# All stages of a software-pipelined conv, Mamba and expert kernel get other slots in its cycle of 32

### Which function is being tuned?

```python
# conv: 32 paths, 64 -> 4 (1x1) -> 4 (3x3) -> 64 (1x1), batch norm and relu after each
x = relu(sum over paths of relu(bn3(relu(bn2(conv3x3(relu(bn1(x @ W1)))))  @ W3)) + x)
t = tokens of x                                  # 8 x 3136 x 64
n = layernorm(layernorm(t)); per direction d:
  u, z = split(n @ in_proj); u = silu(causal_conv4(u))            # 128 wide
  dt = softplus(u @ x_proj[dt] @ dt_proj + bias); B, C = u @ x_proj[B, C]
  h[t] = exp(dt * A) * h[t-1] + dt * B * u       # 128 x 16 states
  y = (sum over states of h * C + u * D) * silu(z) @ out_proj
t = t + y_fwd + y_bwd + layernorm(t)
logits = layernorm(t) @ Wr + br; top 2 of 8 experts, weights renormalised
t = t + sum over the two of weight * (gelu(layernorm(t) * g + b) @ W1 + b1) @ W2 + b2)
```

### What was edited?

Only the tables change. AHEAD goes from 6 groups to 4. The dt scratch is read back earlier (spread0 to spread3 at -10, -8, -4 and -1, before at -5, -2, -2 and 1). The third layer goes into slots 0 to 10 of its chunk, before 0 to 13, and the transposes that sum its paths (FOLD_AT) are bunched otherwise; the fetch of the 3x3 layer's slab goes to -19, before -11. The put transfers of the split activations go to slots before the splits that feed them. The experts' norm starts at -6, before 1, and most other stages move by one to eight slots. Images 0 of the convolution (A_FIRST) and 7 of the experts (E_LAST) keep their tables.

```diff
--- before.py
+++ after.py
@@ -44,31 +44,27 @@
 XW = CH + 6
 ORDER = [4 * p + 2 * (i % 2) + i // 2 for p in range(EX // 2) for i in range(4)]
 RH = 6
-AHEAD = 6
+AHEAD = 4
 
 
 A_ORD = (0, 6, 1, 5, 2, 4, 3)
 F_ORD = (0, 1, 6, 5, 2, 4, 3)
 E_ORD = {"mid": (3, 4, 6, 0, 1, 5, 2), "late": (3, 4, 6, 0, 1, 5, 2), "last": (3, 4, 2, 5, 1, 6, 0)}
-CONV = {"mid": [32 * q - 152 for q in range(NCH)],
-        "first": [-187, -171, -155, -139, 1, 15, 32]}
-ROWS_IN = {"mid": [-188, -178, -166, -146, -114, -82, -50],
-           "first": [-229, -226, -222, -221, -217, -213, -211]}
-TOKENS = {"mid": [32 * q + 160 for q in range(NCH)],
-          "late": [160, 192, 224, 256, 288, 320, 352],
-          "last": [144, 160, 176, 192, 208, 224, 240]}
+CONV = {"mid": [32 * q - 152 for q in range(NCH)], "first": [-187, -171, -155, -139, 1, 15, 32]}
+ROWS_IN = {"mid": [-188, -178, -166, -146, -114, -82, -50], "first": [-229, -226, -222, -221, -217, -213, -211]}
+TOKENS = {"mid": [32 * q + 160 for q in range(NCH)], "late": [32 * q + 160 for q in range(NCH)], "last": [144, 160, 176, 192, 208, 224, 240]}
 LAST = NB * STEPS
 END = NB * G
-STEP_AT = {'fetch_xw': -27, 'x': -20, 'silu_u': -20, 'dt': -17, 'soft_in': -17, 'bb': -12, 'copy_bb': -11, 'cc': -10, 'copy_cc': -9, 'z': -5, 'soft_le': -17, 'soft_ym': -17, 'soft_log': -15, 'soft_dt': -14, 'part0': -14, 'part1': -12, 'part2': -3, 'put_dt': -10, 'spread0': -5, 'spread1': -2, 'spread2': -2, 'spread3': 1, 'skip': 8, 'gather0': 9, 'gather1': 13, 'gather2': 15, 'gather3': 19, 'gate': 19, 'out_proj': 21, 'add_out': 21}
+STEP_AT = {'fetch_xw': -22, 'x': -20, 'silu_u': -20, 'dt': -18, 'soft_in': -17, 'bb': -11, 'copy_bb': -11, 'cc': -9, 'copy_cc': -8, 'z': -5, 'soft_le': -19, 'soft_ym': -17, 'soft_log': -15, 'soft_dt': -14, 'part0': -14, 'part1': -11, 'part2': -4, 'put_dt': -10, 'spread0': -10, 'spread1': -8, 'spread2': -4, 'spread3': -1, 'skip': 8, 'gather0': 9, 'gather1': 12, 'gather2': 14, 'gather3': 20, 'gate': 19, 'out_proj': 22, 'add_out': 21}
 UP_AT = (0, 0, 1, 1, 2, 2, 3, 3, 8, 8, 9, 9, 10, 10, 11, 11)
-DOWN_AT = (5, 7, 12, 15)
-PAIR_AT = (3, 7, 12, 14)
-THIRD_AT = (0, 0, 1, 2, 2, 3, 5, 5, 6, 7, 7, 10, 10, 11, 12, 13)
-FOLD_AT = (3, 5, 6, 8, 9, 11, 14, 14, 14)
-A_AT = {'cut': -11, 'second': -11, 'put0': -9, 'rem1': -9, 'split1': -7, 'put1': -6, 'rem2': -8, 'split2': -6, 'put2': -4, 'arrange': -1, 'x_in': 12, 'paths': 15, 'mean': 16, 'square': 18, 'var': 18, 'power': 18, 'scaled': 21, 'normed': 22, 'norm_T': 25, 'keep_xn': 26}
-F_AT = {'fetch': 1, 'x_T': 3, 'paths_in': 5, 'rows': 8}
+DOWN_AT = (4, 7, 12, 15)
+PAIR_AT = (4, 6, 12, 13)
+THIRD_AT = (0, 0, 1, 2, 2, 3, 3, 4, 5, 6, 6, 7, 7, 8, 9, 10)
+FOLD_AT = (6, 6, 7, 7, 9, 11, 11, 11, 13)
+A_AT = {'cut': -19, 'second': -12, 'put0': -9, 'rem1': -13, 'split1': -8, 'put1': -14, 'rem2': -9, 'split2': -6, 'put2': -12, 'arrange': -8, 'x_in': 10, 'paths': 15, 'mean': 16, 'square': 18, 'var': 16, 'power': 14, 'scaled': 17, 'normed': 18, 'norm_T': 25, 'keep_xn': 29}
+F_AT = {'fetch': -7, 'x_T': 5, 'paths_in': 7, 'rows': 7}
 A_FIRST = {'cut': -22, 'second': -18, 'put0': -16, 'rem1': -16, 'split1': -14, 'put1': -10, 'rem2': -12, 'split2': -9, 'put2': -5, 'arrange': -1, 'x_in': 8, 'paths': 16, 'mean': 17, 'square': 20, 'var': 22, 'power': 23, 'scaled': 27, 'normed': 29, 'norm_T': 32, 'keep_xn': 32}
-E_AT = {'mean': 1, 'square': 2, 'var': 2, 'power': 4, 'normed': 4, 'tokens_T': 9, 'logits': 10, 'compare': 12, 'places': 13, 'lead': 13, 'ask': 16, 'weigh': 19, 'share': 19, 'weights': 21, 'weight_parts': 21, 'parts': 25, 'fold': 49, 'out': 53}
+E_AT = {'mean': -6, 'square': 1, 'var': 0, 'power': 0, 'normed': 2, 'tokens_T': 8, 'logits': 9, 'compare': 8, 'places': 11, 'lead': 11, 'ask': 18, 'weigh': 20, 'share': 22, 'weights': 20, 'weight_parts': 21, 'parts': 27, 'fold': 48, 'out': 50}
 E_LAST = {'mean': 1, 'square': 2, 'var': 2, 'power': 4, 'normed': 4, 'tokens_T': 9, 'logits': 10, 'compare': 12, 'places': 13, 'lead': 13, 'ask': 16, 'weigh': 19, 'share': 19, 'weights': 21, 'weight_parts': 21, 'parts': 25, 'fold': 49, 'out': 53}
 EXPERTS = 24
 def chunk_of(k):
```

### Where does the old version spend its time?

The page is one execution under the profiler, slowest core; times in us unless marked ns, Lnnn a source line. Parts: engine busy times, 40 slices in busy tenths (PEclk is TensorE's granted clock), DMA queues, the critical chain, the costliest instruction groups (busy, mean ns, idle before and its releaser), DMA issues.

```text
span 4682.6 us, 69811 instructions
## 1 busy us (share of the span) xinstructions
PE 4196.8 (90%) x21206; PEld 1770.6 (38%) x21206; DVE 3816.2 (81%) x5673; ACT 3309.7 (71%) x5382; POOL 3928.5 (84%) x5162
## 2 busy tenths in 40 slices
PE   3578889999999999999999999999999999998897
PEld 1233334343434343434343433343433343333332
DVE  2288888888889898888888988888888888888782
ACT  1455566877777777777777777777777777776675
POOL 1378888889888989898988898989898989898882
PEclk9799899999999999999999999999999999999998
DMA  3456665666656666666666666565666666655430
GB/s 81 108 129 159 156 148 133 148 142 144 138 134 152 144 143 138 144 143 145 139 141 143 146 137 148 134 153 137 147 138 144 143 142 141 137 121 118 99 79 5
DMA packets 255529, 623.06 MB, mean 133 GB/s; under 512 B 105268, under 2 KB 170676, under 8 KB 255028
## 3 DMA queue, kind: packets, MB, share of 16 engines
q1 hardware_dynamic: 255156, 618.60, 57.5%
HBM read 540.85 MB, written 77.65 MB: 132 GB/s over the span
## 4 chain that ended last, share of the span: by engine, by line
PE 42%; DVE 16%; POOL 15%; issue 12%; DMA 6%; ACT 6%; SPq 0%; DVEq 0%; POOLq 0%; ACTq 0%
PE ps L679 10%; PE ps L743 8%; DVE hs L1014 6%; POOL hc L1169 6%; DVE ps L1004 5%; DMA dtb<-dt_scratch 4%; PE ps L692 4%; PE ps L814 3%; PE ps L720 3%; ACT hg L893 2%; PE ps L803 2%; PE ps L737 1%; POOL h L1209 1%; PE ps L727 1%; DVE acc L1036 1%
## 5 line engine op out<-in xcount | busy, mean ns | idle before, releaser
L1169 POOL TENSOR_TENSOR hc<-hs,cb 128x448 f32<-128x448 f32 x1792 | 2030.5, 1140 | 397.6 <-PE ps L692 210.0
L1014 DVE TENSOR_TENSOR_SCAN hs<-dtb,state,ps 128x448 f32<-128x448 f32 x1536 | 1754.3, 1142 | 88.3 <-DVE ps L1004 3.4
L1004 DVE TENSOR_TENSOR ps<-ps,bb 128x448 f32<-128x448 f32 x1792 | 1101.2, 615 | 483.9 <-PE ps L679 479.0
L851 ACT ACTIVATE dtb<-dtb,decay 128x448 f32<-128x448 f32 x1792 | 1094.2, 660 | 139.9 <-DMA dtb<-dt_scratch 137.9
L679 PE MATMUL ps<-dux,pick 128*128 128x448 bf16 x3584 | 1030.1, 369 | 40.9 <-DVE hs L1014 33.5
L893 ACT ACTIVATE hg<-ps,be 128x448 f32<-128x448 f32 x896 | 524.5, 632 | 409.4 <-PE ps L743 409.2
L679 PE MATMUL ps<-duz,pick 128*128 128x448 bf16 x1792 | 639.0, 357 | 0.0
L743 PE MATMUL ps<-xn,we 64*128 64x448 f32 x1792 | 574.1, 594 | 8.7 <-ACT hg L893 5.3
L679 PEld LDWEIGHTS ps<-dux,pick 128*128 128x128 bf16 x3584 | 289.9, 100 | 710.0 <-issue 445.2
L692 PE MATMUL ps<-hc,gather 128*32 128x448 f32 x3584 | 440.3, 560 | 0.0
L882 ACT ACTIVATE rz<-ps,bnb 128x448 f32<-128x448 f32 x448 | 281.2, 628 | 224.0 <-PE ps L727 223.8
(11 more groups left out here) (173 smaller groups left out, 6106.7 us busy)
## 6 DMA issues: line engine op xcount, KB each, us to landing
dtb<-dt_scratch SPq DMA_DIRECT2D x448, 896.0 KB, 6.6
slab<-h_scratch SPq DMA_DIRECT2D x168, 290.0 KB, 8.1
dt_scratch<-sp SPq DMA_DIRECT2D x112, 224.0 KB, 1.9
h_scratch<-h2p SPq DMA_DIRECT2D x168, 112.0 KB
h<-h_scratch SPq DMA_DIRECT2D x56, 336.0 KB, 4.3
h_scratch<-h1s SPq DMA_DIRECT2D x56, 232.0 KB, 2.2
xw<-xn_scratch SPq DMA_DIRECT2D x112, 112.8 KB, 2.8
xw<-xn_scratch SPq DMA_DIRECT2D x112, 112.5 KB, 3.9
```

The lines of the kernel that those rows point to most:

```text
L851: A.activation(a, a, ACT.Exp, scale=decay[k % 2][:, i:i + 1]).then_inc(a_ok, 1)
L1004: V.tensor_tensor(bank, bank, bb[:, k % 2, :], ALU.mult).then_inc(bu_ok, 1)
L1014: V.tensor_tensor_scan(rev(hs[:, n % RH, :], d), rev(dtb[i // 4][:, i % 4, :], d), rev(bank, d), state[:, d, i:i + 1] if k % STEPS >= 2 el ...
L1169: P_.tensor_tensor(hc[:, n % 8, :], hs[:, n % RH, :], cb[:, k % 2, :], ALU.mult).then_inc(hc_ok, 1)
```

### How fast was the old version?

| | |
|---|---|
| median of 3 runs | 4679.52 us |
| profiled execution, its own time | 4684.43 us |
| its span | 4682.6 us |
| TensorE (matmul) busy | 4196.8 us (90%) |
| GpSimd busy | 3928.5 us (84%) |
| VectorE busy | 3816.2 us (81%) |
| ScalarE busy | 3309.7 us (71%) |
| mean granted TensorE clock | 0.970 |

### What did the forecast say?

TensorE sets the pace, so only its idling could be won, at most 255 us. Gains of 1.7 us less 0.8 us charged, net 0.9 us in 56 cycles, gave 50 us, so 4630 us, range 4545 to 4725.

### Faster or slower?

The edit cost 14.9% of the run time.

The changed kernel takes 5371.19 us (5363.16 to 5380.41), against 4678.99 us for the kernel before in the same rounds: a ratio of 1.1485, with an interval from 1.145 to 1.152. That is 692 us slower; 4630 us was forecast.

A forecast was written before the change was run, and what follows sets the result against it.

The forecast's parts named there:

- the cost of what comes in: Crowded slot 14 of each 32-slot cycle: TensorE's lead absorbs most, VectorE can run dry; charged 0.8 us a cycle.
- That the change can win only what TensorE idles: Bound: no instruction added or removed, TensorE idles 4.6 us a cycle, so at most 255 us over 56 cycles.
- The gains that were named: Two waits in each cycle, ScalarE's for dt and TensorE's for the experts' last addition, go: together 1.7 us a cycle.
- ScalarE's wait for the read-back of dt: 75.7 us in the steady stretch, 1.9 us a cycle, should go; half counted for TensorE, 1.0 us a cycle.
- TensorE's wait for the experts' last addition: 26.0 us in the steady stretch, 0.7 us a cycle, should go: B product five slots after that fold, not three.
- The cost that was named: Slot 14 holds 6.3 us of TensorE work where a slot lasts 2.4; VectorE may run dry, 0.8 us a cycle.
- The count behind it: Slot 14's products, gathers and transposes come to 6.3 us on TensorE; densest slot before, 19, to 4.8 us.
- The strongest way to the other side: Decays four groups ahead leave scans waiting in experts' activation bursts: 168 us, time 4753 us; chance of slower by over 0.2%, 0.28.

### Why was the prediction wrong?

The forecast was a gain of 50 us (4630 us); the kernel lost 692 us, 15%.

**The main cause** is the order of SyncE's transfers. The change asks for the read-backs of dt from its scratch earlier and for the fetch of xw, the slice of tokens that opens a step, later, so that two read-backs of 896 KB come ahead of the fetch. SyncE waits in order, first for the write of dt to land and for the scans, and only then issues the fetch; xw then lands 9.7 us behind its issue, where it was 3.0 us before. TensorE, two slots behind, waits 8.1 us in each cycle of 32 slots. With the two read-backs put behind the fetch, whose own slot stayed, the kernel took 4843.47 us, and with the fetch alone put four slots ahead 4835.67 us, and in both TensorE's wait for xw was gone: 76 to 77% of the loss is this order. The Trainium skill, in "DMA: Bandwidth & Descriptors", section "Queues, rings and completion order", says that all transfers started by SyncE share one row of rings and that each DMA engine takes up the descriptors of a ring in order. The landing times of 9.7 and 3.8 us, with the read-backs in front of the fetch and behind it, agree. The order costs this much only beside the other new slots: with the same two moves made in the kernel before, xw landed late too, in 8.3 us, but TensorE did not wait for it, and other waits for transfers made the time 5854.2 us (one run).

**The step that failed** is the cost of what comes in, put at 0.8 us a cycle. The sum priced a crowded slot on TensorE and left out the two moved transfers, although both stand in the first lines of the diff; it took an earlier read-back as a gain only. In its place the runs showed a cycle that is 13.5 us longer (91.1 us, before 77.6), 8.1 us of it the wait for xw. What an earlier read-back costs the transfers behind it is seen best by itself: with the early read-backs alone, the kernel before took 5836.64 us (one run), 1160 us more, since SyncE stood in them for the scans (1854.4 us of the stretch from 1000 to 4000 us, before 1315.1) while the small transfers behind them were not issued. The Trainium skill, in "DMA: Bandwidth & Descriptors", section "Rules for kernel authors", advises to issue a transfer early and to wait for its semaphore late; here the early issue had a wait of its own in front, and by these runs it was a loss.

**That the change can win only what TensorE idles** took TensorE's busy time as fixed. No run here was faster than the kernel before, so the bound itself was not tested; but busy time rose from 73.0 to 77.5 us a cycle for the same instructions, while the granted clock fell from 0.99 to 0.92. Where TensorE had stood for 7.66 us, the two products behind it took 1.83 and 1.70 us; in one step of the kernel before, the same two took 0.91 and 0.92 us. So a third of the loss is clock, and more than half of that third came back when the wait for xw went (74.6 us a cycle, at 0.96).

**The gains that were named came.** ScalarE's wait for the read-back of dt went from 75.7 us to 0.8 us in the same stretch, and TensorE's wait for the experts' last addition (26.0 us) is gone. The first hangs on the decays made four groups ahead: with six groups ahead again, ScalarE waited 231.8 us. What the gains were worth by themselves is not to be seen beside the loss.

**The cost that was named** (slot 14 crowded, VectorE runs dry) does not show: with the two read-backs put behind the fetch, VectorE waited 123.8 us for TensorE's spread in the stretch, where it was 296.2 us before. The count behind it was also too high. It gave slot 14 of the cycle 6.3 us by the mean length of a matmul, but matmuls overlap: in the stretch the 2474 spreads were busy for 702.6 us, or 0.28 us each, not 0.36, and the 1248 transposes for 192.2 us, or 0.15 us each, not 0.28; four gathers together took 0.96 us in the trace, not 2.2. By these numbers the slot holds some 3.6 us, an estimate. And slot 13, not 19, was the densest before, with 5.2 us by the prediction's own count.

**The strongest way to the other side was named wrongly.** It was that decays only four groups ahead starve the scans. The scans did wait 265.5 us for ScalarE in the changed kernel, but with six groups ahead again the kernel took 5365.29 us (one run), as long as with four; with the fetch put ahead the wait fell to 51.9 us at four groups. It was for the most part a consequence of the wait for xw.

**What stays open** is the remaining 3.5%, some 160 us. With the fetch ahead TensorE idles 1.1 us more a cycle than in the kernel before and is busy 1.6 us more, at a clock of 0.96. It waits 108.7 us in 37.3 cycles, 2.9 us a cycle, for h3, the input of the convolution's third layer, for which it had no such wait before; other waits got shorter. The chain of waits there shows why (start, us, what; L608 fetches h3, L723 reads it):

```profile
2411.62 6.92 DMA h_scratch<-h2p
2418.55 0.32 SPq L608
...
2419.39 4.70 DMA h<-h_scratch
2424.09 0.14 issue
2424.23 0.91 PE ps L723 x2
```

The last put, which writes what h3 is read from, goes out right behind a read-back, at 2411.62 us, and takes 6.9 us to land. By the trace this is TensorE's largest wait that is new; to put the convolution's slots back did not isolate it, since that gave 6030.96 us by other waits. That it is the cause of the remainder is not shown.

### What carries over to other kernels?

Where one engine issues all transfers in order, read a change of slots as a change of that queue: write down the new order of issue, and for each small transfer ask which wait and which large transfer now stand ahead of it, and when its reader comes. A large transfer that is asked for early is not free: here it delayed the ones behind it, and which of them was the victim depended on the whole order, so such tables are moved and judged together. And a wait of the engine that sets the pace can cost more than its length: here 9.0 us more idling a cycle came with 4.5 us more busy time.

### What did the runs show of the hardware that was not expected?

TensorE's clock can fall behind gaps that are short beside the cycle. In the kernel before with only the fetch of xw put five slots later, TensorE stood for 1.84 us at one place; the windows around it (the stretch and its length; busy us and instructions of PE, PEld, DVE, ACT and POOL; then the granted clock, the DMA share and GB/s) read:

```profile
2400.00:2405.00 5.00, 5.00 (x30) 1.97 (x27) 4.87 (x8) 1.53 (x3) 4.77 (x7) 1.00 1.04 230
2405.00:2407.50 2.50, 0.68 (x3) 0.13 (x3) 2.45 (x4) 1.13 (x3) 2.50 (x5) 1.00 1.04 235
2407.50:2412.00 4.50, 4.48 (x16) 2.08 (x16) 2.59 (x5) 2.28 (x4) 4.13 (x5) 0.60 0.21 45
2412.00:2416.00 4.00, 4.00 (x11) 2.18 (x11) 1.98 (x3) 1.34 (x2) 1.58 (x3) 0.59 0.42 117
2416.00:2420.00 4.00, 4.00 (x27) 1.92 (x26) 3.35 (x5) 3.36 (x5) 1.36 (x2) 1.00 0.55 116
```

For some 8 us behind the gap the granted clock was 0.6 of full, mostly the lower level of 1.2 GHz, though TensorE was busy throughout. In the changed kernel the stretch from 2585 to 2590 us, behind the gap of 7.66 us, had 0.50. The Trainium skill, in "TensorE: Matmul & The Clock Gate", section "What's actually happening", has the throttled state as the default, which activity releases. The return to 1.00 in the row from 2416 us, behind work almost without a gap, agrees.

Not every such gap does it. In the kernel before, TensorE stood for some 1.2 us ahead of one product of the third layer in 28 cycles of the stretch from 1000 to 4000 us. In 20 of them the 5 us behind the gap had 1.00, in 8 they had 0.66, as in these two:

```profile
2513.56:2518.56 5.00, 4.92 (x29) 2.25 (x29) 4.97 (x9) 2.71 (x6) 5.00 (x6) 1.00 0.61 115
2590.71:2595.71 5.00, 5.00 (x20) 2.35 (x21) 4.38 (x7) 1.37 (x3) 5.00 (x6) 0.66 0.30 65
```

What decides between the two is not shown.
